# Two expert layers of a decoder: the split activations of all four batches held at once and made ahead, and the sums of the larger layer added one at a time

## The edit

`yh` and `yl` get a slot for each of the four batches in both layers. The parts of batches 2 and 3 are made during the last units of the first pair: `high` on ScalarE at units 2J-8 and 2J-6, `low` on VectorE at units 2J-6 and 2J-4 in `layer2` and in the loop steps J-3 and J-2 (two units each) in `layer8`. In `layer8` `finish` handles one batch: the sums of batch 0 are added ahead of `rest(2m)` of step J+1, those of batch 1 after `h(2m+1)` of it, and the first down product of each batch of the next pair waits for its own addition alone; at the end, batch 2 is added ahead of the last `rest`. To make room, `rep` of `layer2` moves into unused columns of `big`, and `sc` and `sel` of `layer8` into columns of weights no longer used.

```diff
@@ layer2
-        rep, yh, yl = sb("rep", 2 * R * S), sb("yh", 2 * S, F32R), sb("yl", 2 * S, F32R)
+        yh, yl = sb("yh", B * S, F32R), sb("yl", B * S, F32R)
+        rep = k.big[:, 30 * S:(30 + 2 * R) * S]
@@ tensor
-                    three(nc, gate_bank(n), ..., (yh, yl), sl(n % 2), True, True).then_inc(s["gate"], 1)
+                    three(nc, gate_bank(n), ..., (yh, yl), sl(units[n][2]), True, True).then_inc(s["gate"], 1)
...
@@ scalar
             def high(b):
                 act.wait_ge(s["y_ready"], b + 1)
-                after(act, s["up"], 2 * J + b - 3 if b >= 2 else 0)
-                nc.scalar.activation(yh[:, sl(b % 2)], y[:, sl(b)], ACT.Copy).then_inc(s["y_high"], 1)
+                nc.scalar.activation(yh[:, sl(b)], y[:, sl(b)], ACT.Copy).then_inc(s["y_high"], 1)
...
-                if n == 2 * J - 1:
-                    high(2)
-                    high(3)
+                if n in (2 * J - 8, 2 * J - 6):
+                    high(2 + (n - 2 * J + 8) // 2)
@@ vector
             def low(b):
                 dve.wait_ge(s["y_high"], b + 1)
-                after(dve, s["up"], 2 * J + b - 3 if b >= 2 else 0)
-                nc.vector.tensor_tensor(yl[:, sl(b % 2)], y[:, sl(b)], yh[:, sl(b % 2)].bitcast(F32), ALU.subtract).then_inc(s["y_low"], 1)
+                nc.vector.tensor_tensor(yl[:, sl(b)], y[:, sl(b)], yh[:, sl(b)].bitcast(F32), ALU.subtract).then_inc(s["y_low"], 1)
...
-                    if n == 2 * J:
-                        low(2)
-                        low(3)
+                    if n in (2 * J - 6, 2 * J - 4):
+                        low(2 + (n - 2 * J + 6) // 2)

@@ layer8: yh, yl, high(b), low(b), the gate and up operands and the places of high as above
-        sc, sel, top, mx = sb("sc", 2 * S), sb("sel", S), sb("top", NT * 4), sb("mx", NT)
+        sc, sel, top, mx = k.dead[:, 0:2 * S], k.dead[:, 2 * S:3 * S], sb("top", NT * 4), sb("mx", NT)
@@ tensor
                     if j == 0:
-                        after(pe, s["done"], 2 * pair)
+                        after(pe, s["done"], pair * (m % 2 + 1))
@@ vector
-            def finish(pair):
-                dve.wait_ge(s["down"], 2 * J * (pair + 1))
-                for b in (2 * pair, 2 * pair + 1):
-                    nc.vector.tensor_tensor(x[:, sl(b)], x[:, sl(b)], sums(b), ALU.add).then_inc(s["done"], 1)
+            def finish(b):
+                dve.wait_ge(s["down"], 2 * J * (b // 2 + 1) - 1 + b % 2)
+                nc.vector.tensor_tensor(x[:, sl(b)], x[:, sl(b)], sums(b), ALU.add).then_inc(s["done"], 1)
...
             for m in range(N // 2):
-                if m == J:
-                    low(2)
-                    low(3)
                 dve.wait_ge(s["silu"], 2 * m + 1)
...
                 h(2 * m)
                 if m >= 6 and m % 2 == 0:
                     route(1, (m - 6) // 2)
-                rest(2 * m)
                 if m == J + 1:
                     finish(0)
+                rest(2 * m)
                 h(2 * m + 1)
+                if m == J + 1:
+                    finish(1)
+                if m in (J - 3, J - 2):
+                    low(m - J + 5)
+            finish(2)
             rest(N - 1)
-            finish(1)
+            finish(3)
```

More of the change, by code:

```diff
@@ L843, in _ @@
                     after(pe, s["silu"], n - 1)
-                    three(nc, gate_bank(n), (part(wh, n, 0), part(wl, n, 0)), (yh, yl), sl(n % 2), True, True).then_inc(s["gate"], 1)
+                    three(nc, gate_bank(n), (part(wh, n, 0), part(wl, n, 0)), (yh, yl), sl(units[n][2]), True, True).then_inc(s["gate"], 1)
                     after(pe, s["h"], n - 1)
-                    three(nc, up_bank(n), (part(wh, n, 1), part(wl, n, 1)), (yh, yl), sl(n % 2), True, True).then_inc(s["up"], 1)
+                    three(nc, up_bank(n), (part(wh, n, 1), part(wl, n, 1)), (yh, yl), sl(units[n][2]), True, True).then_inc(s["up"], 1)
                 m = n - LAG
@@ L1583, in layer8 @@
         sb = lambda n, w_, dt=F32: mem.enter_context(nc.sbuf_tensor(f"{n}_{nc.next_id()}", [P, w_], dt))
-        rep, yh, yl = sb("rep", 2 * R * S), sb("yh", 2 * S, F32R), sb("yl", 2 * S, F32R)
+        rep, yh, yl = sb("rep", 2 * R * S), sb("yh", B * S, F32R), sb("yl", B * S, F32R)
         hh, hl = sb("hh", 3 * S, F32R), sb("hl", 3 * S, F32R)
         wh, wl = sb("wh", 3 * 3 * P, F32R), sb("wl", 3 * 3 * P, F32R)
-        sc, sel, top, mx = sb("sc", 2 * S), sb("sel", S), sb("top", NT * 4), sb("mx", NT)
+        sc, sel, top, mx = k.dead[:, 0:2 * S], k.dead[:, 2 * S:3 * S], sb("top", NT * 4), sb("mx", NT)
         every = sb("every", HALF)
```

## The computation

```python
def _L0_ffn_ref(x, gate_w, gate_b, w1, b1, w2, b2):      # 8 experts, the best 2 of each token
    gate_logits = jnp.einsum('bsd,de->bse', x, gate_w) + gate_b
    weights, indices = jax.lax.top_k(gate_logits, 2)
    weights = jax.nn.softmax(weights, axis=-1)
    h = jnp.einsum('bsd,edh->ebsh', x, w1) + b1[:, None, None, :]
    xh, gh = jnp.split(h, 2, axis=-1)
    act = jax.nn.silu(gh) * xh
    out_e = jnp.einsum('ebsf,efd->ebsd', act, w2) + b2[:, None, None, :]
    ...                                                  # weighted sum over the chosen experts

def _L2_ffn_ref(hidden_states, gate_w, w_gate, w_up, w_down):   # 64 experts, the best 8
    logits = x @ gate_w.T
    scores = jax.nn.softmax(logits, axis=-1)
    topk_w, topk_ids = jax.lax.top_k(scores, 8)
    topk_w = topk_w / (topk_w.sum(axis=-1, keepdims=True) + 1e-20)
    ...
    h = jax.nn.silu(g) * u                               # g = x w_gate, u = x w_up, per expert
    out = jax.lax.ragged_dot(h, jnp.swapaxes(w_down, 1, 2), group_sizes)
    ...

x = x + _L0_ffn_ref(_layernorm(x, axis=-1), ...)         # layer2 of the kernel
x = x + _L2_ffn_ref(_layernorm(x, axis=-1), ...)         # layer8 of the kernel
```

## The kernel as it stood

| what | before |
| --- | --- |
| time, median of 3 runs | 2086.64 us |
| the profiled execution: its time | 2085.21 us |
| its span | 2083.5 us |
| TensorE matmul busy | 1885.9 us, 91% |
| VectorE busy | 1376.3 us, 66% |
| ScalarE busy | 1159.7 us, 56% |
| GpSimd busy | 895.7 us, 43% |
| granted TensorE clock, mean | 0.949 |

### One profiled run, no edit

The page is one execution under the profiler, slowest core; times in us unless marked ns, Lnnn a source line. Parts: engine busy times, 40 slices in busy tenths (PEclk is TensorE's granted clock), DMA queues, the critical chain, the costliest instruction groups (busy, mean ns, idle before and its releaser), DMA issues. The chain is left out here.

```text
span 2083.5 us, 50638 instructions
## 1 busy us (share of the span) xinstructions
PE 1885.9 (91%) x20016; PEld 1346.1 (65%) x20016; DVE 1376.3 (66%) x2443; ACT 1159.7 (56%) x2450; POOL 895.7 (43%) x1143
## 2 busy tenths in 40 slices
PE   6789999987579999999999877999899999999886
PEld 4336778854445888888887743888788866633332
DVE  4537778865955777777775334888787767934434
ACT  4656555555767666666664344555555561056553
POOL 0103445520625776767674201666566640044200
PEclk9999999999579999999999888999999998989998
DMA  6000101100004000000000041444344410000100
GB/s 293 1 1 22 42 31 38 35 0 0 1 14 160 14 24 13 24 13 24 14 23 14 22 183 46 131 124 135 112 132 127 127 51 1 2 1 1 37 1 22
DMA packets 31951, 107.00 MB, mean 51 GB/s; under 512 B 9441, under 2 KB 9569, under 8 KB 30817
## 3 DMA queue, kind: packets, MB, share of 16 engines
q1 hardware_dynamic: 30624, 103.58, 14.7%
q10 hardware_dynamic: 1088, 0.13, 0.0%
HBM read 93.67 MB, written 10.03 MB: 50 GB/s over the span
## 5 line engine op out<-in xcount | busy, mean ns | idle before, releaser
L762 PE MATMUL bank<-yh,wl 128*128 128x512 f32 x640 | 253.6, 396 | 12.4 <-issue 5.8
L764 PE MATMUL bank<-yh,wh 128*128 128x512 f32 x640 | 251.7, 393 | 0.0
L763 PE MATMUL bank<-yl,wh 128*128 128x512 f32 x640 | 251.6, 393 | 0.0
L2362 DVE SCALAR_TENSOR_TENSOR big<-bank,pack,big 128x256 f32<-128x256 f32 (+2 forms) x384 | 182.9, 477 | 39.3 <-ACT mask L2251 23.3
L1812 DVE TENSOR_TENSOR hl<-bank,hh 128x512 fp32r<-128x512 f32 x192 | 132.8, 692 | 68.6 <-ACT hh L1745 58.9
L2250 ACT ACTIVATE big<-bank,pack 128x256 f32<-128x256 f32 x192 | 91.5, 477 | 127.3 <-PE bank L2058 123.0
L1745 ACT ACTIVATE hh<-bank 128x512 fp32r<-128x512 f32 x192 | 115.1, 599 | 79.9 <-DVE bank L1807 79.9
L762 PEld LDWEIGHTS bank<-yh,wl 128*128 128x128 f32 x640 | 121.7, 190 | 48.8 <-issue 11.5
L896 ACT ACTIVATE a<-bank,pack 128x512 f32<-128x512 f32 x128 | 88.0, 688 | 104.6 <-PE bank L764 104.6
L754 POOL CAST wh<-big 128x384 fp32r<-128x384 f32 x64 | 61.1, 955 | 192.8 <-PE bank L764 142.8
L1643 POOL TENSOR_TENSOR a<-a,rep 128x512 f32<-128x512 f32 x96 | 125.8, 1310 | 30.2 <-DMA rep<-routing 25.9
(11 more groups left out here) (558 smaller groups left out, 4649.9 us busy)
## 6 DMA issues: line engine op xcount, KB each, us to landing
rep<-routing SPq DMA_DIRECT2D x64, 384.0 KB, 3.4
rep<-routing SPq DMA_DIRECT2D x64, 256.0 KB, 3.9
big<-in_big SPq DMA_DIRECT2D x1, 9216.0 KB, 25.4
rep<-routing SPq DMA_DIRECT2D x16, 512.0 KB, 3.5
gate<-big SPq DMA_DIRECT2D x32, 256.0 KB, 2.0
z<-gate SPq DMA_DIRECT2D x16, 512.0 KB, 3.5
rep<-routing SPq DMA_DIRECT2D x64, 128.0 KB, 3.6
big<-in_big SPq DMA_DIRECT2D x1, 6144.0 KB, 34.3
```

The costliest lines, as they stand in the source:

```text
L762: nc.tensor.matmul(out, pl, dh[:, cur], start=start, stop=False)
L763: nc.tensor.matmul(out, ph, dl[:, cur], start=False, stop=False)
L764: return nc.tensor.matmul(out, ph, dh[:, cur], start=False, stop=stop)
L2362: ins = nc.vector.scalar_tensor_tensor(out=d, in0=conv_in(i, back), scalar=weight(i, 3 - back), in1=d, op0=ALU.mult, op1=ALU.add)
```

## Timing with the edit

Run time stayed within half a per cent, down by 0.42%.

| | before | after |
| --- | --- | --- |
| median, 20 runs each | 2086.55 us (2081.34 to 2094.88) | 2079.61 us (2063.97 to 2091.10) |
| ratio after / before, 95% interval | | 0.9958 (0.9939 to 0.9977) |
| the profiled execution: its time | 2085.21 us | 2086.87 us |
| its span | 2083.5 us | 2085.2 us |
| granted clock, mean | 0.949 | 0.944 |

The kernel became 0.42% faster (0.23% to 0.61%), which is about 9 us of 2087; the medians are 6.9 us apart. The one execution that was profiled is 1.7 us *longer* than the one of before. The stages say why: the two layers that were changed are 4.7 and 4.2 us shorter, and the stages behind them, whose code is the same, took 11.0 us more in this execution (what lies ahead of `layer2` took 3.3 us more, what lies between the two layers 3.7 us less).

The account below looks back on a forecast made before the run. TensorE was taken to bound both expert layers, with gains only where it stands still at the changes of pair. 2.9 + 2.8 + 1.0 + 1.2 = 7.9 us takes 2086.6 to about 2079 us, range 2072 to 2086.

Parts of the forecast that it names:

- all three terms: Gains at the changes of pair: 2.9 us in `layer2`; 2.8 plus 1.0 us, then 1.2 us, in `layer8`.
- TensorE bounds both layers, so its idle time counts in full.: Both expert layers: matmul follows matmul, so the change can gain only at three places where TensorE stands still.
- The stop of `layer2` goes, 2.9 us.: Change of pair in `layer2`: the 2.95 us wait for low parts of batches 2 and 3 goes, gaining 2.9 us.
- The first stop of `layer8`, 2.8 us, and 1.0 us for the slow matmuls behind it.: Change of pair in `layer8`: the 2.82 us wait goes; seven slow matmuls behind cost about 1.5 us, 1.0 counted.
- The second stop: Two additions in `layer8`, 2.82 us: single additions gain 1.9 us, counted as 1.2 because VectorE comes some 0.7 us late.
- A longer unbroken run of matmuls is granted less clock: Strongest way to slower: some 35 more matmuls at 0.63 us cost 8 us, twice as many give 2095; no separate chance.
- The end of `layer8`, forecast at about zero: End of `layer8`: one addition leaves the tail but delays the last low part; about zero.
- Where the tiles lie: Rival in a follow-up run: the gain comes from tile places, about 2079 us with stops unchanged; no chance given.

## Review

### Why the prediction was right in its total and its mechanism, and not in every size

The main cause of the outcome is that TensorE no longer stands at the changes of pair. Of three stops of 2.95, 2.82 and 2.82 us, two are gone and the third is 1.03 us. At these places alone, with the slow matmuls behind one stop, that is 3.2 us in `layer2` and 6.2 us in `layer8`, 9.4 us. The two changed layers as a whole went from 285.5 + 428.0 to 280.7 + 423.8 us, 8.9 us less: in `layer2` 1.4 us came to it by chance, and the rest of `layer8` was 2.0 us longer in this execution. The ratio of 0.9958 (0.9939 to 0.9977) makes 8.8 us of 2086.6, and leaves room for 5 to 13. The forecast was 7.9 us less, 2079 us, and 2079.61 us was measured. That the median came within 1 us of it is luck, as the 20 runs of the changed kernel lie 27 us apart; that all three terms were sized low, by 0.3 to 0.6 us, is what the traces show.

*TensorE bounds both layers, so its idle time counts in full.* Right, and shown: 40 further stops with 48.5 us of idle time lengthened the two layers by some 60 us and the whole by about 58 us. TensorE stands in other places too (1.10 and 2.25 us early in `layer2`, 1.91 and 1.14 us at the start of `layer8`), which the change doesn't touch.

*The stop of `layer2` goes, 2.9 us.* Right: its matmuls start 0.23 us apart across the change, and the 40 matmuls around it take 9.1 us instead of 12.3. With the change of this layer alone it took 280.8 us, practically as long as in the full change. The layer's 4.7 us are more than the stop: the execution before had seven matmuls at half clock behind a 2.25 us wait near the start of the layer, and the one after had none behind the same wait. That part is chance. Another execution of the changed layer had them, and took 282.3 us, 3.2 less than the one before. An execution with only the tiles' places changed had its slow matmuls behind the 2.95 us stop itself and none at the earlier wait, and took 285.5 us as well: against that one the full 4.7 us belong to the stop. So the stop is worth 3.2 us, or 4.7 where the clock falls behind it.

The timeline of the kernel before at this wait, then that of the kernel after:

```profile
216.63 0.76 PE L762 MATMUL bank<-hh,wl 128*128 128x512 f32 x1 [2.25 <-DVE big L951]
217.19 0.63 PE L763 MATMUL bank<-hl,wh 128*128 128x512 f32 x1
```

```profile
219.88 0.47 PE L762 MATMUL bank<-hh,wl 128*128 128x512 f32 x1 [2.25 <-DVE big L949]
```

*The first stop of `layer8`, 2.8 us, and 1.0 us for the slow matmuls behind it.* Right in kind, and a little low: with the high and low parts made at the change of pair again, and nothing else undone, the stop was back with 2.82 us, slow matmuls at a granted clock of 0.50 followed, and the matmuls from the change to the additions took 4.4 us more, of which the slow ones are 1.4. The 0.5 us that the forecast took off since the clock may drop elsewhere was not needed: behind this stop the slow matmuls stood in all four traces that had it, and in none of the four without it.

*The second stop: a gain of 1.9 us, cut to 1.2 since VectorE would be 0.7 us late from the two low parts.* This is the term that was mis-sized: the stop went from 2.82 to 1.03 us, 1.8 us less. With the two additions put together again and nothing else undone it was 3.05 us. The lateness was real, but it was gone before it mattered. In steady running VectorE starts the multiplication of every second unit 0.05 us ahead of the last up matmul of the unit that follows. Right after the two low parts it was 0.60 us behind that matmul, two units later 0.18, and at the additions 0.01 ahead again. The timeline of the kernel after, the first two of these pairs:

```profile
1485.12 0.39 PE L764 MATMUL bank<-yh,wh 128*128 128x512 f32 x1
...
1485.72 0.69 DVE L1801 TENSOR_TENSOR bank<-bank,a 128x512 f32<-128x512 f32 x1
...
1489.47 0.39 PE L764 MATMUL bank<-yh,wh 128*128 128x512 f32 x1
...
1489.65 0.69 DVE L1801 TENSOR_TENSOR bank<-bank,a 128x512 f32<-128x512 f32 x1
```

How far ahead VectorE is goes with the length of this stop to within 0.02 us in all eight traces:

| kernel | multiplication, against the last up matmul ahead of the stop | the stop |
| --- | --- | --- |
| two additions together: before | 0.16 us ahead | 2.82 us |
| ... only the tiles' places changed | 0.12 us ahead | 2.88 us |
| ... the change in `layer2` alone | 0.07 us ahead | 2.92 us |
| ... the kernel after, additions put together | 0.06 us behind | 3.05 us |
| one addition: after | 0.01 us ahead | 1.03 us |
| ... low parts ten units earlier | 0.03 us ahead | 1.00 us |
| ... forty stops added | 0.03 us ahead | 1.00 us |
| ... parts at the change of pair again | 0.31 us ahead | 0.72 us |

From the same place one addition instead of two is thus worth 1.96 us, about what the forecast had before its cut. VectorE waits some 0.67 us for ScalarE ahead of `hl` in every two units (the kernel before has 58.9 us of such waits in the layer, 86 of them). That wait stayed at 0.66 us while VectorE caught up on the low parts; it is the addition it makes room for, which stands right in front of it. What is left of the stop comes from VectorE's order, since the sums of batch 0 were complete 3.6 us before their addition. An addition ahead of an earlier `hl`, in such a wait, may remove it; no run tried that.

*A longer unbroken run of matmuls is granted less clock* was the named way to a slower kernel. In the two layers it didn't come: in the kernel after the granted clock is 1.00 over 383 us of `layer8` with 1673 matmuls, the change of pair among them. The windows view:

```profile
1302.00:1685.00 383.00, 381.97 (x1673) 310.84 (x1672) 311.10 (x499) 221.74 (x374) 258.69 (x278) 1.00 0.42 126
```

Behind the layers the clock does vary, in both kernels: over the 200 us after `layer8` it was 0.92 in the profiled execution before and 0.85 in the one after. The windows view of the kernel before, then of the kernel after:

```profile
1699.40:1899.40 200.00, 192.21 (x1743) 108.69 (x1744) 128.65 (x133) 73.13 (x114) 39.39 (x88) 0.92 0.00 1
```

```profile
1689.90:1889.90 200.00, 189.98 (x1634) 112.61 (x1650) 124.85 (x127) 66.80 (x104) 34.37 (x77) 0.85 0.00 1
```

Everything behind `layer8` took 384.9 and 395.9 us. The change doesn't decide it: with only the tiles' places changed and all stops in it was 0.82 and 397.4 us, with the two additions put together again 0.97 and 378.2 us, and with the parts made earlier 0.95 and 380.0 us. So a single execution can show the changed kernel slower by 1.7 us while it is faster by some 9. Why the clock of that stage differs from one execution to the next stays open. Whether the kernel with its longer matmul runs enters it in a worse state on average was not settled either; the interval of the whole is 4 us to either side.

The end of `layer8`, forecast at about zero: the first of the last three matmuls starts 1.77 us after the one before the wait, against 1.40, and the last addition begins 0.6 us sooner behind the last matmul; a gain of 0.2 us in all.

Where the tiles lie was a rival cause, and it is excluded: moved alone, the ratio was 1.0013 (0.9985 to 1.0041) with all three stops as before.

### What to carry to other kernels

When one engine bounds a stage, list the rows in which it stands and ask of each which work ahead of it could have been done earlier; a second slot that allows it is worth the idle time and, where slow matmuls follow the stop, those too. Split a wait for two results into one wait each, and put the helper engine's extra work right in front of an instruction that waits for a third engine anyway. Where work makes the helper late, follow in the trace how long it stays late before you count that at a stop further on. A change of 0.4% is smaller than what the clock does to an unchanged stage between two executions, so compare the changed stages with each other and the whole only over many runs.

### What the runs showed of the hardware

After a stop the granted clock is sometimes halved (0.50 in the windows view, 1.2 of 2.4 GHz), in the same kernel at the same stop. Counted over the eight traces: behind the 2.82 us stop at the change of pair of `layer8` in 4 of 4; behind the 2.8 to 3.1 us stop at its additions in 2 of 4; behind the 2.95 us stop of `layer2` in 1 of 2; behind the 2.25 us wait early in `layer2` in 3 of 8; behind the three longest of the added waits (1.9, 2.5 and 3.1 us) in all three. Behind the waits of 0.7 to 1.2 us that the additions and the added waits made it was in none of 35. A short wait isn't harmless by its length alone: at the start of `layer8` a wait of 1.14 us comes 2 us behind another wait, and slow matmuls followed in all six traces where that other one was 1.8 to 3.3 us, and in neither of the two where it was 1.0 or 1.3 us. At the very end of the layer two or three slow matmuls stood in 2 of the 4 traces with a wait of 1.38 us there, and in none of the 4 with 1.00. The bursts are mostly 6 to 8 matmuls of 128x512 that last 0.63 us instead of 0.39, about 0.43 us from start to start instead of 0.227, and cost 1.2 to 1.6 us each. The windows view of the kernel before, ahead of the stop of `layer8` and behind it:

```profile
1486.00:1489.00 3.00, 3.00 (x15) 2.48 (x14) 2.85 (x5) 1.85 (x4) 1.69 (x3) 1.00 0.35 113
1493.00:1496.00 3.00, 3.00 (x8) 2.32 (x7) 1.65 (x3) 1.09 (x2) 0.00 (x0) 0.50 0.15 49
```

The Trainium skill, "TensorE: Matmul & The Clock Gate", section "Wait — 56ns, not 53.3ns?", gives 426.7 ns from start to start at half clock and 215.7 ns at full clock for 512 columns. By that the trace agrees at half clock (0.42 to 0.43 us from start to start), and at full clock it shows 0.227 us, 5% more; for these float32r products the measured figure is the one to use.

Over 20 runs of the kernel after, the time and the mean granted clock go together almost entirely (correlation -0.96): 2063.97 us at 0.956, 2091.10 us at 0.941.

The start of `layer8` moves by itself. From the transposition of the routing weights to the first use of them it took 8.5 us in the execution before (1286.57 to 1295.07) and 10.3 us in the one after (1280.66 to 1290.93), with the DMA as what ended the wait. From the first `y` to the matmul with which TensorE resumes it took 25.3 us before and 26.3 after. This is why the layer as a whole shows 4.2 us: 4.6 from the resumption to the last matmul and 0.6 behind it, less 1.0 at the start. In a run with the change in `layer2` alone TensorE resumed from that wait after 0.98 us, in the one with both additions together after 3.29 us; where the tiles lie doesn't decide it, since with the places changed and nothing else the resumption was as before.
